# The tree's first pair moved in front of the last pair's attended products, in a fused audio tower

**Profiler page.** The page is one execution under the profiler, slowest core; times in us unless marked ns, Lnnn a source line. Parts: engine busy times, 40 slices in busy tenths (PEclk is TensorE's granted clock), DMA queues, the critical chain, the costliest instruction groups (busy, mean ns, idle before and its releaser), DMA issues.

```text
span 711.0 us, 11134 instructions
## 1 busy us (share of the span) xinstructions
PE 520.0 (73%) x3843; PEld 297.3 (42%) x3843; DVE 509.1 (72%) x762; ACT 295.4 (42%) x596; POOL 374.0 (53%) x306
## 2 busy tenths in 40 slices
PE   4996398777540099999874955856887766888986
PEld 1454287633210088888651312322232231344432
DVE  4235467788776078888875996999897899556553
ACT  1222223443220156666653633653663622434442
POOL 3112412235777400006788998869886986645230
PEclk9998699798785589999995767976885855599998
DMA  7131656000010470023214111001001000000001
GB/s 173 50 92 53 231 195 212 4 1 17 25 27 25 93 144 0 0 50 68 45 38 103 15 30 42 5 21 33 11 22 44 0 1 0 1 0 1 22 22 42
DMA packets 42966, 34.82 MB, mean 49 GB/s; under 512 B 29473, under 2 KB 37989, under 8 KB 42928
## 3 DMA queue, kind: packets, MB, share of 16 engines
q1 hardware_dynamic: 37904, 26.74, 14.5%
q0 software_dynamic: 5024, 7.59, 4.2%
HBM read 19.23 MB, written 11.07 MB: 43 GB/s over the span
## 4 chain that ended last, share of the span: by engine, by line
PE 42%; POOL 20%; DVE 20%; issue 12%; ACT 3%; DMA 2%; DVEq 0%; POOLq 0%; SPq 0%; ACTq 0%
PE ps L964 6%; POOL front L566 5%; PE ps L710 5%; POOL rear L668 5%; PE ps L947 4%; POOL sorted_dram L544 4%; PE ps L1156 2%; DVE rear L2104 2%; PE ps L1187 2%; PE ps L1097 2%; DVE front L2104 2%; PE ps L1106 2%; PE ps L879 1%; PE ps L804 1%; DVE front L2130 1%
## 5 line engine op out<-in xcount | busy, mean ns | idle before, releaser
L1106 PE MATMUL ps<-front,mid 96*128 96x512 bf16 (+1 forms) x256 | 75.4, 409 | 58.5 <-DVE rear L2065 37.8
L566 POOL DMA_INDIRECT front<-y_dram,sli x56 | 63.0, 1125 | 96.5 <-DMA y_dram<-front 81.4
L1920 DVE TENSOR_TENSOR mid<-ps,mid 128x768 f32<-128x768 f32 x80 | 72.6, 949 | 22.5 <-PE ps L947 22.5
L668 POOL TENSOR_TENSOR rear<-rear 128x736 f32<-128x736 f32 x43 | 78.0, 1819 | 16.1 <-PE ps L1097 10.1
L2104 DVE TENSOR_TENSOR_SCAN rear<-ps,rear 128x736 f32<-128x736 f32 x43 | 72.0, 1679 | 2.6 <-issue 1.4
L1522 ACT ACTIVATE ps<-ps,mid 128x736 f32<-128x736 f32 x64 | 54.3, 848 | 46.7 <-PE ps L1106 46.4
L1106 PEld LDWEIGHTS ps<-front,mid 96*128 96x128 bf16 x256 | 24.0, 114 | 111.7 <-issue 79.7
L544 POOL DMA_INDIRECT sorted_dram<-rows,sli x56 | 56.7, 1013 | 25.8 <-issue 16.9
L2065 DVE TENSOR_TENSOR rear<-ps,rear 128x736 f32<-128x736 f32 x53 | 48.8, 921 | 16.5 <-PE ps L1106 13.6
L964 PE MATMUL ps<-mid 128*64 128x128 f32 x960 | 60.3, 276 | 0.0
L2130 DVE TENSOR_TENSOR front<-front,ps 128x736 f32<-128x736 f32 x32 | 29.5, 920 | 36.0 <-PE ps L1171 26.7
(11 more groups left out here) (316 smaller groups left out, 1128.1 us busy)
## 6 DMA issues: line engine op xcount, KB each, us to landing
rear<-in_tree SPq DMA_DIRECT2D x1, 6144.0 KB, 20.1
front<-rear SPq DMA_DIRECT2D x36, 92.0 KB, 2.2
sorted_dram<-rear POOLq DMA_DIRECT2D x1, 3280.0 KB, 13.7
front<-sorted_dram SPq DMA_DIRECT2D x3, 984.0 KB, 10.6
mid<-in_x SPq DMA_DIRECT2D x8, 187.5 KB, 4.5
mid<-in_x SPq DMA_DIRECT2D x8, 187.2 KB, 4.4
xi_dram<-xn SPq DMA_DIRECT2D x8, 183.8 KB, 2.1
front<-xi_dram SPq DMA_DIRECT2D x8, 183.8 KB, 3.1
```

What stands on the lines that cost most here:

```text
L566: pool.indirect_dma_start(out=yg[:, i, :], out_offset=None, in_=y_dram[0:TILE * STORE_AT[i // SPAN + 1], :], in_offset=bass.IndirectOffset ...
L668: pool.tensor_tensor(hc[:, n % 4, :], hs_of(n), crep[:, n // 8 % 2, :], ALU.mult).then_inc(hc_pool, 1)
L1106: last = pe.matmul(wide_ps[:, base + lo:base + hi], sel, stk[q % 2][:, lane // 4, k * SW + lo:k * SW + hi], start=True, stop=True)
L1920: dve.tensor_tensor(zz[:, 2 * p + i, :].rearrange("p (c t) -> p c t", c=CH), ps[:, 2 * i:2 * i + 2, :].rearrange("p a c -> p (a c)")[:, 0: ...
```

**Timings so far.**

| what | us |
|---|---|
| median of 3 runs (lowest, highest) | 710.97 (710.14, 713.03) |
| the profiled execution: its own time, its span | 712.95, 711.0 |
| GpSimd's 56 indirect stores, L544: first start, last end | 165.73, 241.20 |
| first pair's row numbers on VectorE (L1833) | 164.61 |
| second and third pair's row numbers (L1833) | 184.29, 203.97 |
| last pair's addition (L1734) on VectorE: start, duration | 142.98, 1.09 |
| last pair's centring (L1749, L1751): start, duration | 149.62, 1.08 and 150.74, 1.09 |
| last pair's squares (L1288) on ScalarE: start, duration | 153.42, 0.95 |
| last pair's variance (L1757) on VectorE: start, duration | 154.47, 1.09 |
| last pair's factor (L524, L526) on GpSimd: start, duration | 155.65, 0.26 and 155.99, 2.62 |

**Task.**

```python
def _L0_attn_ref(x, Wk, bk, Wq, bq, Wv, bv, Wr, br):
    ...
    Kh = jax.nn.softmax(Kh, axis=3)
    Qh = jax.nn.softmax(Qh, axis=2)
    ctx = jnp.einsum('nhks,nhvs->nhkv', Kh, Vh)
    att = jnp.einsum('nhkv,nhks->nhvs', ctx, Qh)
    agg = att.reshape(n, VAL_C, N)
    rep = jnp.einsum('ov,nvs->nos', Wr, agg) + br[None, :, None]
    out = rep + xi
    return jnp.transpose(out, (0, 2, 1))

def _L0_ffn_ref(x, w1s, b1s, w2s, b2s):
    ...
    for _ in range(DEPTH + 1):
        all_nodes.append(current)
        score = jnp.einsum('td,td->t', flat_x, w1s[current]) + b1s[current]
        all_logits.append(score)
        choice = ((jnp.sign(score) + 1.0) / 2.0).astype(jnp.int32)
        current = current * 2 + choice + 1
    logits = jnp.stack(all_logits, axis=1)
    path_weights = jax.nn.gelu(jnp.abs(logits), approximate=False)
    for i in range(DEPTH + 1):
        nodes_i = all_nodes[i]
        t_i = jnp.einsum('td,tdo->to', flat_x, w2s[nodes_i]) + b2s[nodes_i]
        out = out + t_i * path_weights[:, i][:, None]
    return out.reshape(B, S, OUTPUT_WIDTH)
...
h = h + _L0_attn_ref(_layernorm(h, axis=-1), ...)
h = h + _L0_ffn_ref(_layernorm(h, axis=-1), ...)
```

**Change tried.** TensorE runs `attended` of the last pair behind the first pair's `slots_back`, and all four scores and all four matches of the first pair come before it. VectorE adds the attended products behind the first pair's `groups_of`, centres behind its `carry_on`, and does the last pair's variance and normalising in the second pair. ScalarE squares the last pair behind the second pair's scores. GpSimd makes the last pair's factor behind its tenth store. The waits for PSUM banks follow.

```diff
                 rstd_tree(t - 2)
             rstd_tree(2)
-            rstd_tree(3)
...
                 for i in range(SPAN * t, SPAN * t + SPAN):
                     pool.indirect_dma_start(out=sorted_dram[:, :], out_offset=bass.IndirectOffsetOnAxis(ap=sli[:, i:i + 1], axis=0),
                                             in_=rows[:, i, :], in_offset=None).then_inc(scattered, 16)
+                    if i == 9:
+                        rstd_tree(3)
...
                 if name == "a1":
                     pe.wait_ge(*((t_pick, after("b1", t - 1, PICKS)) if t else (ctm_vec, B // 2)))
+                    if t == 1:
+                        pe.wait_ge(resid_vec, B // 2)
                 if name == "b0":
                     pe.wait_ge(*((t_raw, 2 * t) if t else (mix_vec, B)))
                 if name == "b1":
-                    pe.wait_ge(*((t_vec, after("past", t - 1, TREE)) if t else (resid_vec, B // 2)))
+                    pe.wait_ge(*((t_vec, after("past", t - 1, TREE)) if t else (resid_vec, B // 2 - 1)))
+                    if t == 0:
+                        pe.wait_ge(xit_act, B // 2)
...
             mixed(last_pair)
-            attended(last_pair)
-            for name in ("a1", "b0"):
+            for name in ("a1", "b0", "b1"):
                 score(0, name)
-            match(0, "a0")
-            score(0, "b1")
-            for name in ("b0", "a1", "b1"):
+            for name in PICKS:
                 match(0, name)
             for t in range(B // 2):
                 more = t < last_pair
                 slots(t, 0)
                 slots(t, 1)
                 slots_back(t)
+                if t == 0:
+                    attended(last_pair)
...
                 if t < B // 2 - 1:
                     rows_out(t + 1)
-                if t == 0:
-                    square(B // 2 - 1)
                 if t < B // 2 - 1:
                     for name in SCORES:
                         score_out(t + 1, name)
+                if t == 0:
+                    square(B // 2 - 1)
...
             variance(last_pair - 1)
-            attention_added(last_pair)
             bit(0, 1)
             for name in PICKS:
                 pick(0, name)
             normal(last_pair - 1)
-            centre(last_pair)
             for t in range(B // 2):
                 groups_of(t)
                 if t == 0:
+                    attention_added(last_pair)
+                if t == 1:
                     variance(last_pair)
                 weight_parts(t)
                 places(t)
...
                     carry_on(t)
                 if t == 0:
+                    centre(last_pair)
+                if t == 1:
                     normal(last_pair)
             page_table()
```

**After the run.** Change in run time: +0.63%.

The changed kernel took 715.80 us (median of 9, 714.01 to 719.66), the kernel before 710.97 us beside it (median of 9, 707.99 to 713.15). The ratio is 1.0063 with a 95% interval of 1.0039 to 1.0087: slower by 0.63%, which is 4.5 us (2.8 to 6.2); the plain quotient of the two medians is 1.0068. The profiled execution of the changed kernel took 714.15 us with a span of 711.8 us; that of the kernel before was one of its slower ones, so the two spans, 711.8 and 711.0, don't show the difference. The stretch in question does.

What follows compares the result with a forecast made beforehand. The prediction took VectorE's row numbers of the first three pairs to bound GpSimd's stores. Its terms, -0.3 + 2.0 + 0.7 = +2.4 us, with hand-overs about +2.7, gave 713.7 us, range 711.2 to 715.7.

Steps and rivals of the forecast that it cites:

- within 0.5%: Case for the whole kernel's time: changed kernel within half a per cent of the kernel before, chance 0.67.
- What counts is when VectorE finishes the row numbers of the first three pairs: At GpSimd's 56 sorted-row stores: third and fourth pair's stores run back to back after the third pair's row numbers.
- Without the attended products ahead of them the picks start 2.4 us earlier: First pair: picks start near 142.7, not 145.12; products' 3.20 us on TensorE leave about 0.3 us gain at the ranks.
- The squares make the slot copies 2.0 us late: ScalarE, second pair: the last pair's squares await centred rows, so both copies end near 173.1 instead of 171.08.
- The variance costs 0.7 us: VectorE, second pair: variance of 1.08 us against a 0.4 us wait for ranks, 0.7 us more.
- GpSimd's factor, moved from ahead of the stores to behind the tenth, adds nothing by itself: Within the first pair's stores: about 3 us, delaying the second pair's to about when their row numbers come; adds nothing.
- hand-overs: Allowance on the summed terms, raising the forecast cost from +2.4 to about +2.7 us.

**Why the prediction was right in direction and too small.**

The prediction was 713.7 us (711.2 to 715.7), with "within 0.5%" as the likeliest case: slower, but little. The kernel became slower by 0.63% (0.39 to 0.87). Its median of 715.80 us is 0.1 us above that range, while 710.97 us times the ratio of 1.0063 is 715.4, just inside; the interval leaves open on which side of the half per cent it lies. That the forecast came this near is in part luck: a gain put 1.6 us too low made up for half of a cost of 3.0 us that was not in the sum at all.

**The main cause.** Two things made the second pair of the tree longer by 5.8 us (25.5 us from the first pair's row numbers to the second's, against 19.7), and the earlier start of the first pair gave back 1.9 us of it. First, the last pair's squares stand in ScalarE's order ahead of the second pair's slot copies and wait there for rows that VectorE centres only after the first pair: TensorE then waits 2.78 us for the copies instead of 0.53. Second, TensorE runs the matmuls behind at a granted clock of 0.50, the 1.2 GHz level, where the kernel before had 0.94 to 1.00: 1.18, 2.72 and 2.82 us for three groups that took 0.69, 1.48 and 1.51. VectorE waits for both, and the stores come with VectorE's row numbers, so the last store ends 3.7 us later, counted from the attention's last mixing step on VectorE, an event ahead of all that was moved (105.7 and 105.6 us in two traces, 101.9 and 102.0 for the kernel before). The layer norm's move alone, with TensorE's order of before, costs as much: 105.7 us and a ratio of 1.0068 (1.0033 to 1.0102). With the squares moved behind the copies the wait was 0.53 us, the last store came 102.6 us after the mixing step and the kernel took 712.69 us, ratio 1.0024 (0.9994 to 1.0055). With eight matmuls of no use put into the wait of 2.78 us (the gap filled) the clock came back, the last store came after 102.5 us and the kernel took 712.11 us, ratio 1.0022 (0.9988 to 1.0056). No run took away both the wait and the half clock.

Step by step:

- *What counts is when VectorE finishes the row numbers of the first three pairs.* Right that the row numbers decide, but the fourth pair's count too. In all eight traces the first store of each later pair starts 0.99 to 1.00 us after its row numbers, and the last store ends 18.4 us after the fourth pair's. The loss is nearly all in the second pair: from the first pair's row numbers to the second's 25.5 instead of 19.7 us, from there to the third's 19.7 in both, and on to the fourth's 18.6 instead of 18.8.
- *Without the attended products ahead of them the picks start 2.4 us earlier, but only 0.3 us of it survives at the ranks, since the products keep their 3.20 us on TensorE.* The start was right (the picks began at 142.46 instead of 145.12), the rest wrong in size. At their new place they took 1.69 us: the clock was 1.00 in 148 to 150 us, where at the old place it was 0.52 from 139.7 to 143. The first store came 24.5 us after the mixing step instead of 26.4: 1.9 us gained. The prediction carried the duration of a matmul group from a place at the half clock to one at the full clock. The gain also needs the norm's move: with the products moved alone the first store came after 26.6 us, with the norm moved alone after 25.8.
- *The squares make the slot copies 2.0 us late.* Right, a little small: 2.25 us (2.78 - 0.53). The prediction's own terms, 2.2 us of centring from 169.27, 0.95 of squares and 0.51 and 0.43 of copies, add up to 173.4 and not to its 173.1, which is 2.3 us late.
- *The variance costs 0.7 us.* Right where it could be seen: with the gap filled and the clock up, the second pair was 2.9 us longer than before, 2.25 of them the squares and 0.6 the variance. In the change itself it was hidden, since VectorE waited 2.41 us for the ranks anyway; there the clock alone stands for 3.6 us of the distance.
- *GpSimd's factor, moved from ahead of the stores to behind the tenth, adds nothing by itself.* Right as far as the runs show. In the change GpSimd waited 3.12 us behind it for the second pair's row numbers, and with the squares moved later still 1.15 us. With the gap filled the profile shows no such wait, but the store again began 1.00 us after the row numbers (186.92 to 187.92), so they account for its start as well. Both these kernels end 0.6 us over the kernel before from the mixing step on because the second pair is still longer than before, by 2.9 us with the gap filled and 3.2 with the squares later, against 1.9 us of earlier start and, from the second pair's row numbers on, 0.4 and 0.6 us of shorter way to the last store. Whether the factor's 3 us (177.38 to 180.63) would hold up the stores once the second pair is as short as before, no run shows.
- *Missing: the clock.* The prediction had no term for TensorE's pace in the second pair. It was worth 3.0 us, the largest single term (25.5 against 22.5 us with the gap filled). It made the sum 3.9 us in the second pair and the first store (-1.9 + 2.25 + 0.6 + 3.0, rounded), of which 0.2 us came back by the fourth pair, where the prediction had 2.4 and, with hand-overs, 2.7. The Trainium skill, "TensorE: Matmul & The Clock Gate", section "What's actually happening", says that the array's clock is passed in full or by half depending on how busy TensorE has lately been; two traces agree, with 0.50 behind 2.78 us of waiting and 1.00 once that gap was filled, but a third kept 0.50 where the waits were short, as the next paragraph says.

The rest between 3.7 us in the traces and 4.5 us (2.8 to 6.2) in the times lies within the interval. What the clock follows is only half settled. Work in the gap brought it back, but with the squares out of the way, and the gap back to 0.53 us, it stayed at 0.50 up to 175 us all the same. So it is not shown that the wait for the copies is what kept the clock down in the changed kernel; it is shown that the half clock cost 3.0 us there. In the run with the squares moved TensorE had finished the second pair's matches at full speed (1.48 us) and then waited 4.49 us for the picks; the kernel before did its matches at the slow pace (2.56 us) and waited 2.91. With the products moved alone it waited 2.72 us, and the clock came back; but the second trace of the changed kernel had the same 2.72 us of waiting and 2.77 us behind the slots, and it did not. Apart from the two kernels themselves each of these is a single trace, and no run separated these waits from one another or from the chance of an execution. Nor is it settled why the products moved alone, with the store stretch only 0.9 us longer, took 716.29 us (ratio 1.0058, 1.0019 to 1.0097).

**What to carry to other kernels.**

Before work is put into an engine's order behind a loop step, look at what that engine does next for the critical chain and when the new work's input will be there: the slack of the engine doesn't help if the input comes late and the queue is in order. Price TensorE's work at the clock of the place where it will stand, and look at the granted clock around every chain of small matmuls on the path; here the half clock cost 3.0 us, more than the wait of 2.25 us just ahead of it. And to compare two traces, count from the last event that both orders share, since the absolute times of single executions lay up to 3 us apart.

**What the runs showed of the hardware.**

- Eight fp32 transposes of 128 by 128 put into a wait of TensorE made the needed work behind them faster (one trace, against the second trace of the changed kernel with the same slots ahead of the gap): `slots_back` 0.69 instead of 1.18 us, the next two groups 1.48 and 1.51 instead of 2.72 and 2.82.
- The same attended products took 3.20 us at a granted clock of 0.52 and 1.69 us at 1.00.
- With the squares moved later the granted clock was 0.50 from 165 to 175 us though TensorE waited only 0.53 and 0.94 us between its groups there (from 164.42 on).
- GpSimd's indirect stores keep step with VectorE. A store mostly took 0.96 us; beside VectorE's multiplication of 105 by 896 elements (192.70, 1.09 us) the one from 192.80 took 1.82 us. And in all eight traces every later pair's first store came 0.99 to 1.00 us after its row numbers.
- From the last store to the end the eight traces took 466.7 to 473.3 us with unchanged code, a wider spread than the effect under study, while the stretch from the mixing step to the last store repeated to 0.1 us in both kernels.
